# Reordered steps in attention and layer 3, a later shared feed-forward, and routing and mixture in one block

**Profiler page.** How to read it: one execution, slowest core, us unless ns; L and a number is a source line. 1 busy time by engine, 2 the same in 40 slices (tenths; PEclk the granted TensorE clock), 3 DMA queues, 4 the chain that set the end, 5 groups by cost and what they waited for, 6 DMA issues and landing times. The chain is left out here.

```text
span 2134.2 us, 43346 instructions
## 1 busy us (share of the span) xinstructions
PE 1682.2 (79%) x12914; PEld 1406.6 (66%) x12914; DVE 1203.0 (56%) x4542; ACT 852.7 (40%) x2667; POOL 810.1 (38%) x1312
## 2 busy tenths in 40 slices
PE   4656999996666994688888699909999958772996
PEld 4545777775656993577777577709999936662663
DVE  5663333338974675578888754514333368862453
ACT  2333444442334661265555343205666613330000
POOL 3440000003333674511111147754656524552565
PEclk8888999998887995599999899958999956665787
DMA  2210000001003430000000211112222242103331
GB/s 72 59 30 8 1 1 1 1 1 38 29 16 112 121 110 6 1 2 2 2 2 2 81 54 48 49 47 66 71 72 72 66 119 80 52 29 69 90 87 46
DMA packets 138272, 96.85 MB, mean 45 GB/s; under 512 B 25692, under 2 KB 128895, under 8 KB 138066
## 3 DMA queue, kind: packets, MB, share of 16 engines
q1 hardware_dynamic: 117586, 65.74, 11.4%
q0 software_dynamic: 13568, 25.90, 3.7%
q10 hardware_dynamic: 6912, 2.65, 0.6%
HBM read 62.95 MB, written 33.35 MB: 45 GB/s over the span
## 5 line engine op out<-in xcount | busy, mean ns | idle before, releaser
L1365 POOL DMA_INDIRECT scratch_made<-FEAT x136 | 152.3, 1120 | 121.7 <-DVE FEAT L1494 118.7
L1429 ACT ACTIVATE FEAT<-BANKS,EXP 128x128 f32<-128x128 f32 x544 | 155.0, 368 | 82.7 <-PE BANKS L1406 82.7
L195 PE MATMUL BANKS<-ident,WA 128*128 128x128 f32 x256 | 60.3, 379 | 161.6 <-DVE WA L189 161.6
L1051 ACT ACTIVATE EXP<-BANKS,NEGMAX 128x128 f32<-128x128 f32 x512 | 138.9, 382 | 59.1 <-DVE NEGMAX L1063 58.9
L195 PEld LDWEIGHTS BANKS<-ident,WA 128*128 128x128 f32 x256 | 41.4, 193 | 172.5 <-DVE WA L189 135.7
L412 PE MATMUL BANKS<-FEAT,ident 128*128 128x256 f32 x588 | 149.9, 383 | 0.0
L1406 PE MATMUL BANKS<-FEAT 128*128 128x128 f32 x1088 | 145.4, 277 | 0.0
L1415 PE MATMUL BANKS<-AUX,FEAT 128*128 x1088 | 144.5, 276 | 0.4 <-ACT FEAT L1429 0.4
L980 POOL COPY EXP<-AUX 128x32 f32<-128x32 f32 x256 | 42.1, 209 | 260.7 <-PE BANKS L1026 260.7
L1168 POOL DMA_INDIRECT scratch_sent<-FEAT,POS x128 | 123.7, 966 | 40.6 <-issue 37.8
L1406 PEld LDWEIGHTS BANKS<-FEAT 128*128 128x128 f32 x1088 | 133.9, 194 | 0.0
(11 more groups left out here) (361 smaller groups left out, 4508.2 us busy)
## 6 DMA issues: line engine op xcount, KB each, us to landing
EXP<-in_L_ffn_W SPq DMA_DIRECT2D x128, 128.0 KB, 2.1
FEAT<-scratch_sent SPq DMA_DIRECT2D x136, 64.5 KB
STAGE<-in_adj SPq DMA_DIRECT2D x32, 256.0 KB, 2.9
EXP<-scratch_made SPq DMA_DIRECT2D x32, 256.0 KB
FEAT<-scratch_sent SPq DMA_DIRECT2D x96, 65.5 KB, 1.9
X<-in_x SPq DMA_DIRECT2D x16, 256.0 KB, 3.2
scratch_sent<-NONE SPq DMA_DIRECT2D x48, 65.5 KB, 3.6
scratch_sent<-FEAT,POS POOLq DMA_INDIRECT x192, 2.3
```

The source lines that it names most:

```text
L195: last = pe.transpose(tile(ps, k), tile(src, k), ident[:])
L1051: last = act.activation(tile(EXS[:, par], 4 * k + n), tile(PS[j], c), ACT.Exp, bias=NEGMAX[:, par, 4 * k + n:4 * k + n + 1])
L1365: pool.indirect_dma_start(out=made2, out_offset=bass.IndirectOffsetOnAxis(ap=XI_I[:, t % R_IN, H:ROW2], axis=0), in_=YO[:, t % R_OUT, :], ...
L1429: last = act.activation(tile(HR[:, t % R_H], c), tile(PS[2 + t % 2], c), ACT.Gelu, bias=BT[:, c, t:t + 1])
```

**Starting point.**

| what | value |
|---|---|
| time, median of 3 runs | 2128.47 us (2125.47 to 2142.16) |
| the profiled execution's own time | 2135.97 us |
| its span | 2134.2 us |
| PE, DVE, ACT, POOL busy | 79%, 56%, 40%, 38% |
| mean granted TensorE clock | 0.858 of full speed |
| attention, second half, and its end | about 1050 to 1220 us of the span |
| routing of layer 2 and shared feed-forward | to 1427 us |
| experts of layer 2 | 1434 to about 1715 us |
| layer 3, graph step and routing | to 1937 us |
| experts of layer 3 | 1945 to 2134 us |

**Computes.**

```python
# layer 2, graph step: attention with 8 heads of 16 and log(adjacency) added to the scores
scores = einsum('bhqd,bhkd->bhqk', q, k) / 4 + log(adjacency + 1e-6)[:, None]
x = x + softmax(scores) @ v @ Wo.T + bo
# layer 2, feed-forward: a shared network plus the top 2 of 8 experts (128 -> 512 -> 128)
xn = layernorm(x)
shared = gelu(xn @ W1s + b1s) @ W2s + b2s
topw, topi = top_k(softmax(xn @ Wr), 2)
x = x + shared + sum_k topw[k] * expert[topi[k]](xn)
# layer 3, graph step: weights quantised to three values
x = x + relu(adj @ (layernorm(x) @ quantize(weight)) + bias)
# layer 3, feed-forward: the top 1 of 32 experts (128 -> 32 -> 128)
xn = layernorm(x)
idx = argmax(xn @ router_w.T + router_b)
x = x + relu(relu(xn @ W1[idx] + b1[idx]) @ W2[idx] + b2[idx])
```

**Patch.** In attention VectorE's part `add` moves ahead of `weigh`. In the routing of layer 2, TensorE's shared feed-forward (`up`, `down`) goes from lags 2 and 3 to 8 and 9, with ten buffers for the transposed input in place of two, and the expert code follows in the same block, so that the barrier between them falls and each engine waits for what it needs. Layer 3 is joined with its experts in the same way; there `norm` moves from VectorE to ScalarE, the router's bias is added by a matmul, two copies of VectorE fall away, the order of the parts changes, and four `keep_warm` matmuls of 128x512 with an unused result come into each of TensorE's steps.

```diff
 # attention, VectorE
-                unrolled(B, [(2, tops), (3, weigh), (5, add), (4, divide)])
+                unrolled(B, [(2, tops), (5, add), (3, weigh), (4, divide)])
 # routing of layer 2
+        XTS = [ring[:, k] for ring in (WA, WB, WD) for k in range(2)] + [EXP[:, 4096 + k * GW:4096 + (k + 1) * GW] for k in range(4)]
+        R_XT = len(XTS)
 # TensorE (xT, logits and up now read XTS[i % R_XT] in place of WB[:, i % 2])
-                in_turn(NG, [(1, xT), (2, logits), (2, up), (5, rank), (3, down)])
+                in_turn(NG, [(1, xT), (2, logits), (5, rank), (8, up), (9, down)])
+
+                pe.wait_ge(s.car, NG)
+                pe.wait_ge(load_e2, 5 * 16)
+                pe.matmul(PS[7][:, 0:E2], ones[:], CAR[:, NG % 4, :], start=True, stop=True).then_inc(s.ex2_tot, 1)
...
 # ScalarE
-                    reused(act, s.h_ps, i, 2, C2)
-                    reused(act, s.lg_ps, i, 2)
-                    act.copy(WB[:, i % 2], PS[0]).then_inc(s.xT, 1)
+                    reused(act, s.h_ps, i, R_XT, C2)
+                    act.copy(XTS[i % R_XT], PS[0]).then_inc(s.xT, 1)
-                in_turn(NG, [(1, xT), (3, th), (2, gelu), (2, twin)])
+                in_turn(NG, [(1, xT), (2, twin), (3, th), (8, gelu)])
 # VectorE
-                in_turn(NG, [(1, norm), (0, stats), (3, top), (6, place), (4, choice), (4, add)])
+                in_turn(NG, [(1, norm), (0, stats), (3, top), (6, place), (4, choice), (10, add)])
 # SyncE, experts of layer 2: the loads wait for the sends, not for the barrier
+                for r in range(R_SEND):
+                    sp.wait_ge(s_sent[r], 2 * G * 16 * len(range(r, NG, R_SEND)))
 # layer 3, TensorE
+                def keep_warm(i):
+                    pe.matmul(BANKS[:, 7, :].rearrange("p (g h) -> p g h", g=G), ident[:], ident[:].unsqueeze(1).to_broadcast([P, G, H]),
+                              start=True, stop=True)
-                    for k in range(G):
-                        last = pe.matmul(PS[5][:, k * E3:(k + 1) * E3], tile(WF[:, i % 2], k), rw3[:], start=True, stop=True)
+                    pe.matmul(PS[5][:, 0:G * E3].rearrange("p (g e) -> p g e", g=G), ones[0:1, :],
+                              rbrow[:].unsqueeze(1).to_broadcast([1, G, E3]), start=True, stop=False, skip_group_check=True)
+                    for k in range(G):
+                        last = pe.matmul(PS[5][:, k * E3:(k + 1) * E3], tile(WF[:, i % 2], k), rw3[:],
+                                         start=False, stop=(k == G - 1), skip_group_check=True)
-                in_turn(NG, [(2, conv), (1, xT), (5, rank), (4, logits), (1, support), (3, feat)])
+                in_turn(NG, [(2, conv), (0, keep_warm), (4, logits), (1, xT), (0, keep_warm), (3, feat), (0, keep_warm),
+                             (1, support), (5, rank), (0, keep_warm)])
+
+                pe.wait_ge(s.car, NG)
+                pe.matmul(PS[7][:, 0:E3], ones[:], CAR3[:, NG % 4, :], start=True, stop=True).then_inc(s.ex3_tot, 1)
...
 # layer 3, ScalarE
+                def norm(i):
+                    act.wait_ge(s.shift1, i + 1)
+                    reused(act, s.x_ps, i, 2)
+                    for k in range(G):
+                        last = act.activation(tile(WA[:, i % 2], k), cols(X, G * i + k, H), ACT.Identity,
+                                              scale=RS[:, i % 2, 1, k:k + 1], bias=NB3[:, i % 2, k:k + 1])
+                    last.then_inc(s.xn, 1)
-                in_turn(NG, [(1, xT), (1, support), (3, norm2), (3, feat)])
+                in_turn(NG, [(1, norm), (1, xT), (3, norm2), (3, feat), (1, support)])
 # layer 3, VectorE
-                    normalise(v, i, i % 2, WA, MV, RS, 1, s.xn)
+                    v.scalar_tensor_tensor(NB3[:, i % 2, :], MV[:, i % 2, :, 0], -1.0, RS[:, i % 2, 1, :], ALU.mult, ALU.mult
+                                           ).then_inc(s.shift1, 1)
-                    v.tensor_tensor(LG3[:, par], PS[5][:, 0:G * E3].rearrange("p (g e) -> p g e", g=G),
-                                    rb3[:].unsqueeze(1).to_broadcast([P, G, E3]), ALU.add).then_inc(s.lg, 1)
-                        last = v.max(TOP3[:, par, k, :], LG3[:, par, k, :])
+                        last = v.max(TOP3[:, par, k, :], PS[5][:, k * E3:(k + 1) * E3])
-                    v.tensor_copy(IDXG3[:, par], IDX3[:, par]).then_inc(s.idf, 1)
-                in_turn(NG, [(1, norm), (3, shift), (0, combine), (0, stats), (6, place), (5, choice), (2, add), (4, top)])
+                in_turn(NG, [(1, shift1), (0, combine), (0, stats), (5, choice), (3, shift), (2, add), (4, top), (6, place)])
```

More of the change, by code:

```diff
@@ new lines, in program @@
+        YO = FEAT[:, 1500:1500 + R_OUT * H].rearrange("p (a n) -> p a n", a=R_OUT)
+        HR = FEAT[:, 4096:4096 + R_H * F2].rearrange("p (a n) -> p a n", a=R_H)
+        W1R = FEAT[:, 6144:6144 + R_W * F2].rearrange("p (a n) -> p a n", a=R_W)
+        GE = room(0, NT2 * E2).rearrange("p (t e) -> p t e", e=E2)
+        PRP = room(1200, NT2 * E2).rearrange("p (t e) -> p t e", e=E2)
+        TT = lb("TT", [P, NT2])[:]
+        PREV, TOE, DD, ROWF, ONEH = (room(2600 + 200 * k, NT2) for k in range(5))
@@ new lines, in program @@
+        BT = room(4096, C2 * NT2).rearrange("p (c t) -> p c t", c=C2)
+        ZROW = lb("ZROW", [P, E2], INT32)
+        AI = lb("AI", [P, E2], INT32)
+        BI = lb("BI", [P, E2], INT32)
+        NTF = lb("NTF", [P, E2])
+        TRI = lb("TRI", [P, E2, E2])
+        CUP = lb("CUP", [P, E2, E2])
+        CUM = lb("CUM", [P, E2])
+        PIDX = lb("PIDX", [P, 1])
+        EOF = lb("EOF", [P, NT2])
+        EOFI = lb("EOFI", [P, NT2], INT32)
+        ROWI = lb("ROWI", [P, NT2], INT32)
+        with nc.Block() as block:
@@ L1172, in _, with send @@
                     pool.wait_ge(s_sent[r], 2 * G * 16 * len(range(r, NG, R_SEND)))
+                def send(t):
+                    pool.wait_ge(s.ex2_y, t + 1)
+                    pool.indirect_dma_start(out=made2, out_offset=bass.IndirectOffsetOnAxis(ap=XI_I[:, t % R_IN, H:ROW2], axis=0),
+                                            in_=YO[:, t % R_OUT, :], in_offset=None).then_inc(s_out[t % R_OUT], 16)
+                in_turn(NT2, [(0, send)])
+                for k in range(R_OUT):
+                    pool.wait_ge(s_out[k], 16 * (NT2 // R_OUT))
@@ new lines, in _, with load @@
+            @block.sync
+            def _(sp):
+                sp.dma_start(wr2[:], a["L2_ffn_Wr"]).then_inc(s.w, 16)
+                sp.dma_start(W1_sh, a["L2_ffn_W1s"]).then_inc(load_sh, 16)
+                sp.dma_start(W2_sh, a["L2_ffn_W2s"].rearrange("(c p) d -> p c d", p=P)).then_inc(load_sh, 16)
+                sp.dma_start(b1_2[:], a["L2_ffn_b1s_T"]).then_inc(load_sh, 16)
+                sp.dma_start(W1_2, a["L2_ffn_W1p"].rearrange("e d f -> d e f")).then_inc(load_e2, 16)
+                sp.dma_start(W2_2, a["L2_ffn_W2p"].rearrange("e (c p) d -> p (e c) d", p=P)).then_inc(load_e2, 16)
+                sp.dma_start(B1P[:], a["L2_ffn_b1p"]).then_inc(load_e2, 16)
+                sp.dma_start(B2BC[:].rearrange("p e d -> p (e d)"),
+                             a["L2_ffn_b2p"].rearrange("e d -> (e d)").partition_broadcast(P)).then_inc(load_e2, 16)
+                sp.dma_start(B2SH[:], a["L2_ffn_b2s"].partition_broadcast(P)).then_inc(load_e2, 16)
+                sp.wait_ge(s.ctab, 4)
+                for k in range(E2):
+                    sp.dma_start(sent2[E2 * CAP2 + k * P:E2 * CAP2 + (k + 1) * P, :], NONE2[:, E2 + k:E2 + k + ROW2]).then_inc(s.blank, 16)
+                sp.wait_ge(s.blank, 1 + E2 * 16)
+                def load(t):
+                    r = sp.value_load(ROWI[0:1, t:t + 1]).with_bounds(min_val=0, max_val=ROWS2 - P)
+                    if t >= R_IN:
+                        sp.wait_ge(s_out[t % R_OUT], 16 * (t // R_OUT))
+                    sp.dma_start(XI[:, t % R_IN, :], sent2[bass.ds(r, P), :]).then_inc(s_in[t % R_IN], 16)
+                sp.wait_ge(s.ex2_zr, 1)
+                for e in range(E2):
+                    r = sp.value_load(ZROW[0:1, e:e + 1]).with_bounds(min_val=0, max_val=ROWS2 - P)
+                    sp.dma_start(sent2[bass.ds(r, P), :], NONE2[:, e:e + ROW2]).then_inc(s.ex2_blank, 16)
+                sp.wait_ge(s.ex2_tab, 1)
+                for r in range(R_SEND):
+                    sp.wait_ge(s_sent[r], 2 * G * 16 * len(range(r, NG, R_SEND)))
+                sp.wait_ge(s.ex2_blank, E2 * 16)
+                in_turn(NT2, [(0, load)])
@@ L1186, in logits @@
                     for k in range(G):
-                        last = pe.matmul(PS[1][:, k * E2:(k + 1) * E2], tile(WB[:, i % 2], k), wr2[:], start=True, stop=True)
+                        last = pe.matmul(PS[1][:, k * E2:(k + 1) * E2], tile(XTS[i % R_XT], k), wr2[:], start=True, stop=True)
                     last.then_inc(s.lg_ps, 1)
@@ L1224, in _, with turn, up, down @@
                 pe.wait_ge(s.ctab, 4)
-                in_turn(NG, [(1, xT), (2, logits), (2, up), (5, rank), (3, down)])
```

(203 more changed lines are left out.)

524 lines of the change are left out of this document (127 added, 397 removed), and 13 rows, old and new, of the table s.

**After the run.** Run time went down by 3.8%.

The changed kernel takes 2052.18 us (median of 4 runs, 2048.02 to 2054.75) against 2128.78 us before: a ratio of 0.9623, 95% interval 0.9589 to 0.9656, faster by 76.6 us. The profiled executions took 2054.29 us (span 2052.6, clock 0.889) and 2135.97 us (span 2134.2, clock 0.858).

A forecast was written before the change was run, and what follows sets the result against it. It took attention as a VectorE-TensorE loop, layer 2's routing as bound by GpSimd's sends, and layer 3's VectorE and TensorE as busy. Gains of 22, 20, 28 and 15 us sum to 85, taken as 77: 2051 us, between 2012 and 2092.

The forecast's parts named there:

- Attention: VectorE's addition ahead of the weighing releases TensorE 1.3 us sooner; 0.35 us for each of 64 steps, 22 us gained.
- Layer 2: Routing of layer 2: first send some 8 us earlier, and expert loads sooner after the last send; together 20 us.
- Layer 3's steps: Layer 3's groups: VectorE loses 1.4 us, four warming matmuls lift the clock; 12.3 us becomes some 10.5, 28 us in all.
- Layer 3's last barrier: Last block: the count could follow the rank at 1930 us instead of 1945.3, gaining 15 us.
- The way to slower: Layer 3's clock stays at half, 64 warming matmuls cost 65 us, attention stays bound: about 2135 us; slower: 0.03.

**Why the time came out as forecast, and two of its terms did not.**

The forecast was 2051 us, the measurement 2052.18, from a sum of four gains. The direction and the places were right. Two of the four sizes were wrong, one 19 us too small and one 20 us or more too large, and they cancelled: that the total came within some 1 us is luck.

- **Attention: the mechanism was right, the size half of what it is.** Moving VectorE's addition ahead of the weighing was to release TensorE's projections sooner; that it does. The forecast took 0.35 us a step, 22 us. The traces show 4.72 us a step become 4.02, and the stage 311.1 us become 269.8: 41 us. With this move alone in the old kernel the median fell by 35 us, to 2094.02 (26 to 40 by the interval of the ratio); with it alone undone in the new kernel the median rose by 39 us, to 2091.05. It is the main cause of the result, about half of the 76.6 us. The part that failed: the forecast named VectorE's own 4.2 us as the new limit and discounted even what that left, by guess. The busy times before, 42.85 and 40.16 of 50 us, make 4.05 us of TensorE and 3.79 of VectorE in a step of 4.72; the new step of 4.02 us is TensorE's work end to end, and the engines ended 100% and 95% busy. The addition's operand was ready when the maxima before it were done, so moving it up cost VectorE next to no wait (2.0 us in all 64 steps).
  The Trainium skill, TensorE: Matmul & The Clock Gate, in its section Architectural detail, calls VectorE and ScalarE strict first-in, first-out queues. The trace agrees: before the change, an addition of 0.28 us, its operand there, stood behind 1.28 us of weighing and held TensorE up for 0.66 us.
- **Layer 2: 20 us forecast, 17 us in the trace, with the parts a little otherwise.** The first send was to come 8 us sooner and came 11.4 us sooner after attention; send to load was to shrink by 12 us and shrank by 5.6, to 11.9, since the count of rows waits in TensorE's queue for the late feed-forward, and the table and eight writes of blank rows by SyncE follow it. With the feed-forward at its old place in the joined block that gap is 2.9 us, but the first send is 13 us later, and the kernel takes 2060.17 us. The sends themselves, 172.6 us, did not move at all.
- **Layer 3's steps: 28 us forecast, 8 us at most found. This step failed.** It said that four warming matmuls cost 0.52 us each and that a higher clock saves more than they add. The clock did rise, from 0.65 to 0.99 of full speed between the stage's first and last mixture. But one costs 1.02 us: the profile has two records for each fp32 matmul of 128x512, and I divided the 65.9 us of such a group by its 128 records and not by its 64 matmuls. Four come to 4.1 us a step, three of them outside any gap, and TensorE's round became 11.5 us. The last eleven steps took 11.4 us on average, against 11.7 and 11.2 us in two profiled executions of the old stage, for which the forecast had taken 12.3; the whole stage took 207.1 us, against 215.0 and 209.0.
  VectorE was to lose 1.4 us of work a group, and it did lose 1.3 (158.4 us busy in the stage became 138.1). But TensorE's round had become the longer one, so VectorE waited 24.2 us for the convolution in place of 4.1. Without any warming matmul the kernel takes 2052.59 us, the same. With two, both where TensorE waits for ScalarE anyhow, that wait of VectorE is 3.5 us, the step shown in the trace 9.40 us, and the kernel takes 2029.22 us.
  Of the clock's two levels, 1.2 and 2.4 GHz, the Trainium skill, TensorE: Matmul & The Clock Gate, Part 1, says that the slow one is the default and that activity lifts it. The traces agree: the mean over the stage was 0.71 of the upper level without the warming matmuls, 0.89 with two and 0.99 with four. The time did not follow the clock, and which engine waited for which was to be read from the profile.
- **Layer 3's last barrier: 15 us forecast, 16 us found.** The count was to follow the ranking instead of the barrier; it came 10 us ahead of the last send rather than 9 us behind, and send to load went from 30.5 to 14.2 us. Most of these 14.2 us are writes of blank rows, 16 of them by SyncE, which start after the count. The experts behind it took 3 us longer in the profiled execution. I do not explain those 3 us: over the executions profiled here that stretch, with the same code, ranged from 161.5 to 170.5 us.
- **The way to slower** was a clock that stays low while the warming matmuls cost over 1 us each. Their price was indeed 1 us; the clock rose, and attention and the joined blocks gave 75 us in any case.

What stays open: which of layer 3's other edits (the first normalisation on ScalarE, the logits read straight from PSUM, the new order) gives the gain that the stage shows. With no warming matmuls its stretch from first mixture to last send is 201.7 us, against 215.0 and 209.0 us in two profiled executions with the old stage. They were not tried one by one. Open too is whether the two warming matmuls do better than four by their place or by their number.

**What to carry to other kernels.**

In a loop between two engines, look for the short instruction that releases the other engine and stands behind a long one that nobody waits for; if its operand is already there, put it first, and count the whole of the wait that it ends, up to where one of the engines is full. An instruction that only holds the clock up belongs where the timeline shows a wait of its engine; elsewhere it lengthens that engine's round. Check first whether the stage waits for TensorE at all. Divide a group's busy time by its matmuls and not by its records: here one fp32 matmul is two records, so the price was double.

**What the runs showed of the hardware that was not expected.**

- The highest clock was not the fastest. Between first and last mixture layer 3 took 126 us at a clock of 0.89, with two warming matmuls a step, 150 us at 0.99 with four, and 144 us at 0.71 with none.
- Moving the shared feed-forward out of the first steps of layer 2's routing lowered the clock there: between attention's last addition and the first send it was 0.50 (1168 to 1202 us), where the old order had 0.81 (1210 to 1254 us). The transposes of a group took 1.1 us there, where the old order had 0.6 from its third group on, and still the first send came 11.4 us sooner, since the 7.6 us of feed-forward matmuls a group were gone.
- Runs of one kernel lay 4.5 us apart with two warming matmuls and 16 us with none (four runs each). With four they lay 6.7, 6.1 and 15.1 us apart in three kernels, so a closer spread is not shown to come from the warming.
